# Spilled weight tiles stored from GpSimd's queue behind their product, instead of from SyncE's queue twelve tiles later

## The edit

The store of tile p, for p below 16, moves out of `feed`, which SyncE runs, into the loop that GpSimd runs, behind the multiplication of tile p. GpSimd's queue waits there until its own product is finished and issues the DMA, then goes on to the next clamp. The bytes, the semaphores and the waits of VectorE and of the late loads stay as they were.

```diff
-STORE_LAG = 12
...
     def feed(self, eng, p):
         if p + AHEAD < TILES:
             self.load_codes(eng, p + AHEAD)
             self.load_scales(eng, p + AHEAD)
-        if 0 <= p - STORE_LAG < SPILL:
-            self.store(eng, p - STORE_LAG)
...
             if p + 1 < TILES:
                 self.clamp(pool, p + 1)
             self.scale(pool, p)
+            if p < SPILL:
+                self.store(pool, p)
```

## The program it belongs to

```python
def dequant4(codes, absmax):                     # codes int32 0..15, one absmax for 64 columns
    w = NF4[codes].reshape(o, i // BLOCK, BLOCK) * absmax[:, :, None]
    return w.reshape(o, i)
...
x = layernorm(x + attention(x, Wq, Wk, Wv, Wo))  # x (2, 512, 1024) float32, 16 heads, rotary, causal
x = layernorm(x + fake_quant(x) @ fake_quant(ctx_4096))
Wg, Wu = dequant4(g_codes, g_absmax).T, dequant4(u_codes, u_absmax).T   # 1024 x 2752
Wd = dequant4(d_codes, d_absmax).T                                      # 2752 x 1024
y1 = x @ Wg + x @ g_lora_a @ g_lora_b
y2 = x @ Wu + x @ u_lora_a @ u_lora_b
x3 = relu(y1) * y2
x = layernorm(x + x3 @ Wd + x3 @ d_lora_a @ d_lora_b)
```

## The kernel as it stood

| | |
|---|---|
| time, median of 3 runs | 427.15 us (424.82 to 435.21) |
| profiled execution | 422.43 us; span of its slowest core 420.6 us |
| busy | PE 364.1 us (87%), ACT 313.5 (75%), DVE 300.4 (71%), POOL 260.4 (62%) |
| DMA busy by fortieths of the span, in tenths | 7999994999995699674126903678685340669301 |
| PE busy, the same slices | 3999999999998699899998724996998999668992 |
| `spill<-ring` | 16 issues of 512 KB on SPq, median 10.8 us from issue to landing |
| bytes moved | 86.70 MB, mean 206 GB/s |

### One profiled run, no edit

How to read it: one execution, slowest core, us unless ns; L and a number is a source line. 1 busy time by engine, 2 the same in 40 slices (tenths; PEclk the granted TensorE clock), 3 DMA queues, 4 the chain that set the end, 5 groups by cost and what they waited for, 6 DMA issues and landing times. The chain is left out here.

```text
span 420.6 us, 4270 instructions; the slowest of 8 cores (407.8 to 420.6 us)
## 1 busy us (share of the span) xinstructions
PE 364.1 (87%) x1214; PEld 209.2 (50%) x1214; DVE 300.4 (71%) x349; ACT 313.5 (75%) x342; POOL 260.4 (62%) x152
## 2 busy tenths in 40 slices
PE   3999999999998699899998724996999998668992
PEld 1446545888887356556663212442444443443440
DVE  0265969996765596986667788997876876868504
ACT  1664687778798765876768855899999999899500
POOL 2133676767778353674465534698888898788800
PEclk9999999999999555555579878798999999999998
DMA  7999994999995699674126903678685340669301
GB/s 210 326 336 300 318 303 144 251 318 285 327 300 169 156 296 323 210 265 135 39 101 184 317 24 80 189 185 272 173 300 181 100 162 3 222 189 356 143 2 50
DMA packets 27592, 86.70 MB, mean 206 GB/s; under 512 B 4080, under 2 KB 5488, under 8 KB 27504
## 3 DMA queue, kind: packets, MB, share of 16 engines
q1 hardware_dynamic: 27568, 86.43, 65.3%
HBM read 74.88 MB, written 8.91 MB: 199 GB/s over the span
## 5 line engine op out<-in xcount | busy, mean ns | idle before, releaser
L272 POOL TENSOR_TENSOR ring<-ring,scale_rows 128x1024 f32<-128x1024 f32 x66 | 170.8, 2588 | 101.3 <-DVE ring L252 100.2
L252 DVE TENSOR_TENSOR ring<-term_b,sum 128x1024 f32<-128x1024 f32 x66 | 80.7, 1223 | 35.3 <-ACT term_b L193 34.2
L193 ACT ACTIVATE bent<-code,slope_bias 128x1024 f32<-128x1024 int32 x66 | 75.5, 1144 | 27.9 <-DMA code<-in_codes 26.0
L1019 PE MATMUL gu<-ring,x2T 128*128 128x512 f32 (+1 forms) x192 | 81.4, 578 | 13.6 <-POOL ring L272 9.0
L243 DVE SCALAR_TENSOR_TENSOR sum<-term_a,sum 128x1024 f32<-128x1024 f32 x66 | 80.4, 1219 | 13.0 <-ACT term_a L193 12.4
L229 DVE TENSOR_SCALAR clamp_a<-code 128x1024 f32<-128x1024 int32 x66 | 73.1, 1107 | 18.3 <-DMA code<-in_codes 18.2
L260 POOL TENSOR_SCALAR sum<-code 128x1024 f32<-128x1024 int32 x66 | 74.5, 1129 | 17.4 <-DMA code<-in_codes 12.0
L193 ACT ACTIVATE term_a<-bent,slope_bias 128x1024 f32<-128x1024 f32 x66 | 73.1, 1108 | 13.8 <-DVE sum L243 13.8
L193 ACT ACTIVATE bent<-bent,slope_bias 128x1024 f32<-128x1024 f32 x66 | 75.3, 1141 | 0.0
L193 ACT ACTIVATE term_b<-clamp_a,slope_bias 128x1024 f32<-128x1024 f32 x66 | 73.0, 1107 | 1.7 <-DVE ring L252 1.7
L1019 PEld LDWEIGHTS gu<-ring,x2T 128*128 128x128 f32 x192 | 36.8, 196 | 56.2 <-issue 42.1
(11 more groups left out here) (116 smaller groups left out, 289.7 us busy)
## 6 DMA issues: line engine op xcount, KB each, us to landing
code<-in_codes SPq DMA_DIRECT2D x66, 512.0 KB, 6.4
w_qkv_slots<-in_w_qkv SPq DMA_DIRECT2D x24, 512.0 KB, 9.7
spill<-ring SPq DMA_DIRECT2D x16, 512.0 KB, 10.8
late<-spill SPq DMA_DIRECT2D x16, 512.0 KB, 6.6
ctx_raw<-in_ctx SPq DMA_DIRECT2D x8, 512.0 KB, 7.6
wo_slots<-in_w_o SPq DMA_DIRECT2D x6, 512.0 KB, 11.1
scale_rows<-in_scales SPq DMA_DIRECT2D x10, 256.0 KB, 5.2
x_all<-in_xT SPq DMA_DIRECT2D x4, 512.0 KB, 10.3
```

The costliest lines, as they stand in the source:

```text
L193: self.nc.scalar.activation(out, src, ACT.Prelu, bias=self.bias[:, j:j + 1], scale=scale, alpha=alpha).then_inc(done, 1)
L252: self.nc.vector.tensor_tensor(self.ring[:, slot_of(p)], self.term_b[:], total, ALU.add).then_inc(self.b_added, 1)
L272: self.nc.gpsimd.tensor_tensor(slot, slot, rows, ALU.mult).then_inc(self.weight_ready, 1)
L1019: last = nc.tensor.matmul(to, x2T[:, kt], tile[:, k * wide:(k + 1) * wide], start=kt == 0 and not begun, stop=begun and kt == KT - 1)
```

## Expected

Up to 138 us TensorE and the dequantization, short of codes, were taken to bound the kernel together. 427 us plus 5 for later code loads minus 2 given back in the attention made 430 us, range 422 to 441.

## On the chip

The kernel now needs 2.5% more time.

| | before | after |
|---|---|---|
| time, median of 4 runs each, taken side by side | 430.25 us (424.82 to 435.21) | 436.82 us (433.95 to 438.26) |
| ratio | | 1.0246, 95% interval [1.014, 1.0352] |
| profiled execution, span of its slowest core | 422.43 us, 420.6 us | 437.67 us, 435.4 us |
| span, median of the 8 cores | 413.4 us | 430.5 us |
| first matmul of the attention, median of 8 cores (range) | 138.0 us (135.8 to 143.1) | 152.6 us (148.4 to 156.0) |

The change made the kernel slower: the interval lies above 1. Whether by more than 2% it leaves open. A second timing, beside other kernels on one chip, gave 1.0377 [1.0303, 1.0451]; this may be too high, since in all four of its executions some cores had a granted clock of 0.82 to 0.84 instead of the usual 0.86 to 0.87.

The account below looks back on a forecast made before the run.

Parts of the forecast that it names:

- The likeliest case: Whole kernel: time within 2% of before, chance 0.61; faster by over 2% had 0.10, slower by over 2% 0.29.
- The phase ends with the dequantization and TensorE together: Up to 138 us: TensorE's work and the 21st tile's dequantization end together, with the attention's first matmul right behind.
- Code loads land later, and the phase ends about 5 us later: Before the attention: eight more stores, 14 us of DMA time, less free DMA time, end the phase about 5 us later.
- At worst the projection weights come late, TensorE stops, and the whole 14 us shows: Projection phase: late codes hold SyncE's queue, weights come late, total 441 us; slower by over 2% had chance 0.29.
- Stores on a second queue take their share ahead of the code loads: Before the attention: strongest way to end clearly slower, leading to 441 us; slower by over 2% had chance 0.29.
- GpSimd's issues, 7 us in all, are off the path: GpSimd: 16 issues at 0.43 us each, 7 us, on an engine busy 17.5 of 30 us, so no time added.
- The attention phase gets 2 us back: Attention phase: 4.2 MB less traffic beside its context and weight loads, worth perhaps 2 us.

## Looking back

### Why the prediction was right and where it was wrong

**The main cause of the outcome.** Storing each tile at once brings 8.4 MB of writes from 94 to 183 us into 25 to 133 us, where the DMA engines were already full, and they displace the loads that the phase waits for. Code loads between 20 and 110 us take 14.0 us to land instead of 9.0, weight loads 13.5 instead of 8.0 (medians over the cores), and the attention starts at 152.6 us instead of 138.0. With the same GpSimd issues but 1/32 of the bytes, the loss is gone (ratio 0.9935, start at 139.2 us); with the bytes at their old time, still on GpSimd's queue, it is 0.5%, though the attention starts 4.6 us later than before (142.6 us); with the bytes early on SyncE's queue, three tiles behind their product, it is 1.2% to 1.75%, and the attention starts 6.9 and 7.9 us later than before (two executions of that kernel). Beyond that, the runs give 3.7 us to the stores before 45 us and 1.3 us to GpSimd's queue at the end of the phase; 2 to 3 us of the 14.6 stay unassigned, and two executions of the changed kernel differ by 1.6 us there (152.6 and 151.0 us).

**The time.** 430 us was predicted, with a range of 422 to 441; 436.8 us was measured, in the range. The likeliest case was no change within 2%. The ratio of 1.0246 [1.014, 1.0352] has its middle above that and its lower end inside it; a second timing, 1.0377 [1.0303, 1.0451], lies wholly above. The loss by the first ratio is about 10 us, against 3 predicted.

**"The phase ends with the dequantization and TensorE together": right before the change, not after it.** Before, the last product ended within 3 us of TensorE's last matmul on seven of eight cores. After, the product ends last on all eight, by 3 to 7 us; on the slowest core it starts at 152.01 us and ends at 154.4 us, and TensorE's last matmul of the phase ends at 150.7 us (92.19 + 58.49).

**"Code loads land later, and the phase ends about 5 us later": right mechanism, wrong size. This is the step that failed.** The attention started 14.6 us later. The 5 us came from 14 us of DMA time for eight more stores before the attention, less the free time of the DMA engines in the window from 60 to 90 us (share 0.79) and in the last 30 us. The traces have seven more stores (16 instead of 9), 3.7 MB or 12 us at 305 GB/s, and none of the free time was filled: from the launch to the attention, the DMA share leaves an estimated 18.6 us free before the change and 20.4 us after it (medians of the 8 cores).

The free time was not out of reach in principle. With the same 16 stores issued by SyncE's queue three tiles behind their product, all before the attention as well, it falls to 13.7 and 13.9 us in two executions, the share from 60 to 90 us is 0.98 on that kernel's slowest core, and the start moves by 6.9 and 7.9 us. What the sum left out is that very early stores delay the issue of the loads that should fill it. On the slowest core ScalarE and VectorE waited 7.0 and 5.3 us for one tile of codes; VectorE's rotation of k stood behind that wait, SyncE's gather waited for the rotation, and the next codes and the next weight, in the same queue behind the gather, were issued 10 us later than before (82.60 against 72.50 us for the codes). The DMA share from 60 to 90 us stayed at 0.82 there, although 13 stores instead of 5 were issued by 110 us.

**"At worst the projection weights come late, TensorE stops, and the whole 14 us shows": near in the number, not in the way.** TensorE did stop, for 10.3 us on the slowest core, waiting for a weight, and the start moved by 14.6 us. But TensorE did not end the phase on any core, 1.3 us of the 14.6 have nothing to do with bytes, and the same seven stores on SyncE's queue cost half. That the sum agrees with 14 us is in part chance.

**"Stores on a second queue take their share ahead of the code loads": seen in the landing times; what it costs is not separated.** GpSimd's stores land in 9.2 us among loads that take 14 to 16; stores behind SyncE's own loads took 12.8 us. With nearly the same store times, GpSimd's queue, two tiles behind the product, starts the attention at 147.3 us and SyncE's, three behind, at 145.9 us; of these 1.4 us, 1.3 us lie behind the last product of the phase and only 0.2 us before it. The Trainium skill, DMA: Bandwidth & Descriptors (Issuing engines are not separate DMA queues), says that DMAs of several engines run on the same 16 DMA engines and interleave, and that issuing from more of them saves only issue time; the traces agree, with 78.5% and 16.6% of these engines' time going to the two queues side by side and no time saved. The ratios of the two kernels, 1.0312 and 1.0118, lie further apart than their starts, but the first rests on two executions, and GpSimd's kernel had two stores fewer under way by 110 us, so the size of this share stays open. Whether ScalarE's queue would behave in the same way was not tried.

**"GpSimd's issues, 7 us in all, are off the path": right but for 1.3 us.** They took 0.62 us each, 9.9 us in all, plus 4.8 us of waiting for its own products, and with the same issues and 1/32 of the bytes the last product of the phase started at 135.2 us, as before (135.3). But from that product's start to the attention's first matmul it is 4.02 us on all eight cores of the kernels that store from GpSimd's queue at once, with all bytes or 1/32 of them, against 2.7 us with SyncE's queue. The prediction had no such term.

**"The attention phase gets 2 us back": wrong.** GpSimd's waits for the context loads fell from 12.7 to 7.4 us on the slowest cores, and from the start of the attention to the last layer's first matmul the median core took 122.0 us instead of 120.3, so no time came back.

### What to carry to other kernels

A store that nobody waits for soon belongs where the DMA engines are idle, not right behind its producer; before moving it, read the DMA share of the stretch that it enters. Idle DMA time inside such a stretch is slack only as far as the loads reach it: where one in-order queue mixes loads with waits for other engines, one late load delays the issue of the next ones as well. Here the same stores filled part of that time when they came three tiles behind their product, and none of it when they came at once. When a transfer moves to another engine's queue, look at the end of the phase too: the queue added 1.3 us there that no sum of issues would show.

### What the runs showed of the hardware that was not expected

Between 20 and 110 us, a store issued by GpSimd lands in almost the same time whether SyncE's loads are quick or slow: median 9.0 us with code loads landing in 9.6 us (stores ten tiles behind, four or five of them in this stretch), 9.1 us with code loads at 14.0 us (stores at once). GpSimd pays as much for a store of 16 KB (0.60 us an issue) as for one of 512 KB (0.62 us); the small one lands in about 6.1 us.

With stores on GpSimd's queue, the end of the projection phase takes 1.3 us longer, from the start of GpSimd's last product to the next matmul of TensorE: 4.02 us on all eight cores, for stores of 512 KB and of 16 KB, the last of them issued about 20 us earlier, against 2.70 us with stores on SyncE's queue. With one more store issued behind that product it is 6.1 us.

TensorE's stop cost it more than 10.3 us, though the phase did not end with TensorE. It was idle from 81.9 to 92.2 us; the granted clock was 1.00 from 70 to 80 us, 0.50 from 90 to 95 us, which is 1.2 GHz instead of 2.4 GHz, and 1.00 again from 100 us. Before the change it was 1.00 from 30 to 120 us. The 256 matmuls behind the stop, the v projections, took 58.5 us instead of 55.5.
